# Both rotation products of a local attention moved to VectorE, the squares taken from PSUM, and the copy of the rows left out

## The chip, the cores and the metric

The kernel runs on one core of a Trainium2 chip. The metric is the device time of one execution in microseconds (us). Five engines run side by side, each through its own list of instructions in order, and wait for one another on counters: TensorE (matrix products, PE in the rows, its weight loads PEld), VectorE (DVE), ScalarE (ACT), GpSimd (POOL) and SyncE (SP, transfers).

## The reference

The whole computation is a four-layer network on x of shape (4, 256, 128) with a cross-attention and a feed-forward block in each layer. The change touches the feed-forward block of layer 0, which is itself a two-layer network with local attention. For each batch and layer it computes, cut to what matters:

```python
h = shift_token(x)
q, k, v = jnp.split(h @ wqkv, 3, axis=-1)          # 256 x 512 each, 8 heads of 64
q = l2norm(q) * qs
k = l2norm(k) * ksc
q = q * cos * scale + rotate_half(q) * sin * scale
k = k * cos / scale + rotate_half(k) * sin / scale
o = local_attention(q, k, v)                       # windows of 64, looking one window back
x = x + o @ wo
h = layernorm(shift_token(x)) * lg + lb
a, g = jnp.split(h @ w1 + b1, 2, axis=-1)
x = x + (a * gelu(g)) @ w2 + b2
```

The norms are applied after the rotation in the kernel: the rotation is linear, so the rows are multiplied by cosine and sine first, and the factors from the sums of squares come later.

## The kernel before, in words

The function `local_layers` handles eight pieces, i = 0 to 7 (two layers of four batches of 256 rows). The attention of a piece has four pairs of heads, and `PairAttention` is a pipeline over steps s with one pair per step: scores on TensorE, masks with a row minimum on VectorE (L283), exponentials on ScalarE (L247), normalisation on GpSimd (L308), transposes on TensorE (L194), copies of these on VectorE (L292) and ScalarE (L259), products with the values on TensorE (L207). Each engine's order is written out by hand: in each step a hook `between(s, part)` is called at parts 0, 1, 2, and a table in it says at which step, counted from the piece's first pair, which part of the piece's other work is issued. Four steps make a piece.

The front of a piece, at steps -5 to -1, overlaps with the attention of the piece before. TensorE transposes the rows (L602), ScalarE and VectorE copy them shifted (L710, L793), and `project_qk(i, t)` multiplies half t (128 rows) with the weights of q and k into two PSUM banks (L617). Both halves and the values (`project_v`, L626) use the same two banks in turn, so each projection waits until the banks are read. In the kernel before, for each half:

- `rows` on ScalarE copies the two banks to SBUF (L718) and then squares the copy (L720),
- `times_cos` on VectorE waits for that copy, multiplies the banks with the cosine table (L801) and frees the banks,
- `times_sin` on GpSimd multiplies the copy with the sine table, in two instructions because the halves of a head are exchanged (L768), and `add_sin` adds the two products (L775),
- VectorE sums the squares of both halves (L805), clips and scales the sums (`norms_in`, L809), ScalarE takes logarithm and exponential of them (L580, L581), VectorE refines that and multiplies k with it (L819).

The order in the engines' lists around it: on VectorE, the normalisation of the MLP rows of the piece three earlier (`norm_out`, L847 and L850), first cosine product, a copy of transposed probabilities (L292), second cosine product, the masks of the next pair, both sums of squares, L809, L292, the MLP's multiplication (`multiply`, L855). On ScalarE: exponentials, `rows` of half 0, copies of the attention (L235, L259), `rows` of half 1, the copy of the transposed MLP rows (`copy_h`, L733), exponentials of the next pair, the gate (a table load L737, L740, a table load L742). On TensorE: transposes of the MLP rows (L661), second projection, transposes and values of a pair, the MLP's hidden layer (`hidden`, L674), scores, the MLP's output projection (`project_mlp`, L682), projection of the values. The hidden layer and its gate exist beside pieces 3 to 7, since piece i - 3 is then in its MLP; beside pieces 0 to 2 there is none.

Of the kernel before, what the change touches and what calls it, by code (L numbers as in the profile page):

```python
# [17 lines left out]
ALU = mybir.AluOpType  # L18
ACT = mybir.ActivationFunctionType
# [3 lines left out]
P = 128  # L23
NT = S // P
# [3 lines left out]
DH = 64  # L28
H16, H8 = 16, 8
# [508 lines left out]
def local_layers(net):  # L538
# [1 line left out]


    nc = net.nc
    (dve_link, act_link, cleared, zT_turned, zT_ready, qk_ready, rows_copied, squares_ready, cos_done, summed, sin_ready, front_var,
     front_seed, added, rotated, qk_turned, q_copied, k_copied, v_ready, v_copied, o_ready, z_ready, shifted, mlp_var,
     mlp_seed, rows_ready, hT_turned, hT_ready, gate_in, gated, hidden_ready, mlp_ready, z_done, *att) = net.signals(43)
    m = net.local
    half = slice(D // 2, D)
    HPS = H8 // 2
    S0, T0, PV, MLP, FRONT = 0, 2, 4, 5, 6
    FRONT_COLS, MLP_COLS = slice(0, 16 * NT), slice(16 * NT, 16 * NT + NT)  # L550

    def layer(i):
        return i // B

    def weights(i):
        return net.wf[layer(i)]
# [16 lines left out]
    def slot(s, part, step, at):  # L573

        i, rest = divmod(s - step, HPS)
        return i if rest == 0 and 0 <= i < SLOTS and part == at else None

    def seed(act, link, cols, var_ready, i, seed_ready):
        act.wait_ge(var_ready, i + 1)
        link(nc.scalar.activation(net.lnv[:, cols], net.veps[:, cols], ACT.Ln))  # L580
        nc.scalar.activation(net.seed[:, cols], net.lnv[:, cols], ACT.Exp, scale=-0.5).then_inc(seed_ready, 1)  # L581
# [11 lines left out]
    with nc.Block() as block:  # L593
        @block.tensor
        def _(pe):
# [9 lines left out]
            def project_qk(i, t):  # L605
                if t == 0:
                    pe.wait_ge(zT_ready, 2 * (i + 1))
                    if i >= 1:
                        pe.wait_ge(k_copied, NT * i)
                    if i % B == 0:  # L610
                        pe.wait_ge(net.wf_loaded, net.wf_count * (layer(i) + 1))
                        if i == 0:
                            pe.wait_ge(cleared, 2)
                else:
                    pe.wait_ge(cos_done, NT * i + t)
                for part in range(2):
                    last = nc.tensor.matmul(net.ps[:, FRONT + part, :], m["hT"][:, i % 2, t * P:(t + 1) * P],  # L617
                                            weights(i)["qkv"][:, part * BANK:(part + 1) * BANK], start=True, stop=True)
                last.then_inc(qk_ready, 1)

            def project_v(i):
                pe.wait_ge(cos_done, NT * (i + 1))
                if i >= 3:
                    pe.wait_ge(hidden_ready, len(HC) * (i - 2))
                for t in range(NT):
                    nc.tensor.matmul(net.ps[:, FRONT + t, :], m["hT"][:, i % 2, t * P:(t + 1) * P], weights(i)["qkv"][:, 2 * BANK:3 * BANK],  # L626
                                     start=True, stop=True).then_inc(v_ready, 1)
# [36 lines left out]
            def hidden(i):  # L664
                pe.wait_ge(hT_ready, i + 1)
                f = i + 3
                if f < SLOTS:
                    pe.wait_ge(cos_done, NT * (f + 1))
                else:
                    pe.wait_ge(q_copied, NT * SLOTS)  # L670
                    pe.wait_ge(k_copied, NT * SLOTS)
                for c, (c0, cn) in enumerate(HC):
                    for part in range(2):
                        last = nc.tensor.matmul(net.ps[0:cn, MLP + c, part * S:(part + 1) * S],  # L674
                                                weights(i)["w1"][:, part * HID + c0:part * HID + c0 + cn], m["hnT"][:], start=True, stop=True)
                    last.then_inc(gate_in, 1)
# [28 lines left out]
        def _(act):  # L705
# [3 lines left out]
                act.wait_ge(zT_turned, i + 1)  # L709
                nc.scalar.copy(m["hT"][0:D // 2, i % 2, :], net.ps[0:D // 2, FRONT, 0:S]).then_inc(zT_ready, 1)  # L710

            def rows(i, t):
                act.wait_ge(qk_ready, NT * i + t + 1)
                if i >= 1:
                    act.wait_ge(sin_ready, NT * (i - 1) + t + 1)
                    act.wait_ge(summed, NT * (i - 1) + t + 1)
                src = net.ps[:, FRONT:FRONT + 2, :].rearrange("p b n -> p (b n)")
                nc.scalar.copy(m["qk"][:, t, :], src).then_inc(rows_copied, 1)  # L718
                act.wait_ge(rows_copied, NT * i + t + 1)
                nc.scalar.activation(m["squares"][:, t, :], m["qk"][:, t, :], ACT.Square).then_inc(squares_ready, 1)  # L720

            def copy_q(i, t):
                act.wait_ge(qk_turned, 2 * (NT * i + t) + 1)
# [19 lines left out]

            def between(s, part):
                for step, at, piece in ((-5, 2, columns), (7, 2, lambda i: seed(act, link, MLP_COLS, mlp_var, i, mlp_seed)),
                                        (-4, 0, lambda i: rows(i, 0)), (-4, 2, lambda i: rows(i, 1)), (8, 2, copy_h), (9, 0, gate),
                                        (-3, 2, lambda i: seed(act, link, FRONT_COLS, front_var, i, front_seed)), (-2, 2, copy_v),
                                        (-2, 2, lambda i: copy_q(i, 0)), (-1, 0, lambda i: copy_q(i, 1))):
                    i = slot(s, part, step, at)
                    if i is not None:  # L750
                        piece(i)
# [5 lines left out]

        @block.gpsimd
        def _(pool):
            def times_sin(i, t):  # L760
                pool.wait_ge(rows_copied, NT * i + t + 1)
                if i >= 1:
                    pool.wait_ge(added, NT * (i - 1) + t + 1)
                x = m["qk"][:, t, :].rearrange("p (a h d) -> p a h d", a=2, d=DH)
                y = m["sin"][:, t, :].rearrange("p (a h d) -> p a h d", a=2, d=DH)
                sin = net.sin_t[:, layer(i), t, :, :]
                for a, b in ((0, 32), (32, 0)):
                    last = nc.gpsimd.tensor_tensor(y[:, :, :, a:a + 32], x[:, :, :, b:b + 32],  # L768
                                                   sin[:, :, a:a + 32].unsqueeze(2).to_broadcast([P, 2, H8, 32]), ALU.mult)
                last.then_inc(sin_ready, 1)  # L770

            def add_sin(i, t):
                pool.wait_ge(sin_ready, NT * i + t + 1)
                pool.wait_ge(cos_done, NT * i + t + 1)
                nc.gpsimd.tensor_tensor(m["rot"][:, t, :], m["rot"][:, t, :], m["sin"][:, t, :], ALU.add).then_inc(added, 1)  # L775

            def between(s, part):
                for step, at, piece in ((-4, 0, lambda i: times_sin(i, 0)), (-4, 2, lambda i: add_sin(i, 0)), (-4, 2, lambda i: times_sin(i, 1)),
                                        (-3, 0, lambda i: add_sin(i, 1))):
                    i = slot(s, part, step, at)  # L780
                    if i is not None:
                        piece(i)
            attn.pool(nc, pool, between, first, steps)

        @block.vector
        def _(dve):
# [5 lines left out]
                dve.wait_ge(zT_turned, i + 1)  # L792
                nc.vector.tensor_copy(m["hT"][half, i % 2, 1:S], net.ps[half, FRONT, 0:S - 1]).then_inc(zT_ready, 1)  # L793

            def times_cos(i, t):
                dve.wait_ge(rows_copied, NT * i + t + 1)
                if i >= 1:
                    dve.wait_ge(qk_turned, 2 * (NT * (i - 1) + t + 1))
                x = net.ps[:, FRONT:FRONT + 2, :].rearrange("p a (h d) -> p a h d", d=DH)
                y = m["rot"][:, t, :].rearrange("p (a h d) -> p a h d", a=2, d=DH)  # L800
                nc.vector.tensor_tensor(y, x, net.cos_t[:, layer(i), t, :, :].unsqueeze(2).to_broadcast([P, 2, H8, DH]), ALU.mult).then_inc(cos_done, 1)  # L801

            def sum_squares(i, t):
                dve.wait_ge(squares_ready, NT * i + t + 1)
# [60 lines left out]

            def between(s, part):
                for step, at, piece in ((-5, 2, columns), (7, 0, add_output), (-1, 0, lambda i: copy_k(i, 1)), (7, 2, norm_in), (8, 0, norm_out),
                                        (-4, 0, lambda i: times_cos(i, 0)), (-4, 2, lambda i: times_cos(i, 1)),
                                        (-3, 0, lambda i: sum_squares(i, 0)), (-3, 0, lambda i: sum_squares(i, 1)), (-3, 0, norms_in),
                                        (9, 2, multiply), (-2, 0, norms_out), (-2, 0, lambda i: norm_k(i, 0)), (10, 0, add_mlp),  # L870
                                        (-2, 2, lambda i: norm_k(i, 1)), (-2, 2, lambda i: copy_k(i, 0))):
                    i = slot(s, part, step, at)
                    if i is not None:
                        piece(i)
# [1354 lines left out]
```

## Time and profile before

| | us |
|---|---|
| median of three runs | 1195.1 |
| lowest and highest run | 1193.78, 1196.55 |
| profiled execution, device time | 1194.01 |
| profiled execution, span of the trace | 1192.2 |
| TensorE busy | 996.9 (84%) |
| VectorE busy | 726.0 (61%) |
| ScalarE busy | 585.0 (49%) |
| GpSimd busy | 313.7 (26%) |

The span is the time between the first and the last instruction in the trace, and the device time is that of the same execution. The busy times are sums over the whole span, whose stages have different limits. The eight fronts lie between about 190 and 430 us. The granted clock is TensorE's, as a share of full speed (2.4 GHz); it has two levels, 1.2 and 2.4 GHz, and its mean over this span is 0.921.

### The profile page before, as it was taken

To read this page: it belongs to the slowest core of one execution; us is meant where nothing else is said; L and a number is where in the kernel's file an instruction comes from. 1 tells how busy PE (TensorE), PEld (TensorE's weight loads), DVE (VectorE), ACT (ScalarE), POOL (GpSimd) and SP (SyncE) were. 2 spreads that over 40 slices of the span, in tenths; PEclk is the share of its full clock that TensorE was granted. 3 is DMA by queue.
4 is the path that set the end of the run, shared out by engine and by line. 5 is a ranking of instruction groups with operands and counts; after the bars stand their busy time and mean duration, and the time that the engine had idled before them with its cause. 6 is when DMAs were issued, how large, how long until landed. Compare 5 with 4: busy or idle time off the path is not lost. (4 is left out here: it accounts for less than half of the span.)

```text
span 1192.2 us, 19931 instructions
## 1 busy us (share of the span) xinstructions
PE 996.9 (84%) x6488; PEld 699.9 (59%) x6488; DVE 726.0 (61%) x2681; ACT 585.0 (49%) x1546; POOL 313.7 (26%) x454
## 2 busy tenths in 40 slices
PE   3999995678787886599999899996999983785698
PEld 2777772345555565357567577574777752474368
DVE  3676664566777663467275474673756579687641
ACT  2776773456767674256265364562333312373312
POOL 0433333455555520024043042241000020000071
PEclk9999998789999998699899899997999985887799
DMA  8200000000000000500000000000000040000000
GB/s 290 90 2 1 1 2 1 1 1 1 1 1 2 1 1 1 228 1 2 0 0 0 0 0 0 0 0 1 1 1 2 1 159 0 1 1 21 1 1 18
DMA packets 15014, 24.81 MB, mean 21 GB/s; under 512 B 2220, under 2 KB 12503, under 8 KB 14168
## 3 DMA queue, kind: packets, MB, share of 16 engines
q1 hardware_dynamic: 14936, 23.86, 5.7%
q8 instruction: 38, 0.62, 0.2%
q14 instruction: 40, 0.33, 0.1%
HBM read 23.33 MB, written 0.52 MB: 20 GB/s over the span
## 5 line engine op out<-in xcount | busy, mean ns | idle before, releaser
L308 POOL TENSOR_SCALAR arena<-arena,recip 128x256 f32<-128x256 f32 (+3 forms) x384 | 199.5, 533 | 485.2 <-DVE recip L268 485.1
L247 ACT ACTIVATE arena<-arena,negmax 128x256 f32<-128x256 f32 (+3 forms) x384 | 208.5, 544 | 119.5 <-DVE negmax L283 119.1
L194 PE MATMUL ps<-ident,arena 128*128 128x128 f32 x960 | 158.1, 286 | 21.6 <-DVE arena L292 12.2
L194 PEld LDWEIGHTS ps<-ident,arena 128*128 128x128 f32 x960 | 106.9, 143 | 83.9 <-issue 49.4
L182 PE MATMUL ps<-arena 64*128 64x256 f32 (+2 forms) x1024 | 136.6, 387 | 7.0 <-DVE negmax L283 5.9
L207 PE MATMUL ps<-arena 128*64 128x128 f32 (+1 forms) x1536 | 134.5, 311 | 0.0
L283 DVE CUSTOM_DVE_ANT_0 arena<-ps,kmask_all 128x512 f32<-128x512 f32 x128 | 86.9, 689 | 32.9 <-PE ps L182 31.7
L182 PEld LDWEIGHTS ps<-arena 64*128 64x128 f32 x1024 | 84.5, 188 | 37.4 <-issue 21.9
L207 PEld LDWEIGHTS ps<-arena 128*64 128x64 f32 x1536 | 86.4, 137 | 33.3 <-issue 18.3
L292 DVE COPY arena<-ps 128x512 f32<-128x512 f32 (+1 forms) x128 | 83.4, 651 | 13.8 <-PE ps L194 13.7
L283 DVE CUSTOM_DVE_ANT_0 arena<-ps,mask 128x256 f32<-128x256 f32 x128 | 49.0, 421 | 63.7 <-PE ps L182 41.0
L259 ACT COPY arena<-ps 128x512 f32<-128x512 f32 (+1 forms) x128 | 71.3, 557 | 16.4 <-PE ps L194 14.0
L1203 ACT ACTIVATE arena<-ps 128x512 f32<-128x512 f32 x72 | 42.9, 597 | 70.4 <-PE ps L1169 70.4
L1179 PEld LDWEIGHTS ps<-experts,arena 128*128 128x128 f32 x576 | 67.0, 192 | 8.1 <-issue 8.1
L247 ACT ACTIVATION_READ_ACCUMULATOR arena<-arena,negmax 128x1 f32 x384 | 71.8, 187 | 0.0
L1179 PE MATMUL ps<-experts,arena 128*128 128x128 f32 x576 | 67.1, 275 | 0.0
L1169 PE MATMUL ps<-arena,experts 128*128 128x512 f32 x144 | 66.5, 607 | 0.0
L120 DVE COPY arena<-ps 128x512 f32<-128x512 f32 x40 | 27.7, 692 | 55.9 <-PE ps L112 55.9
L1226 DVE SCALAR_TENSOR_TENSOR arena<-ps,arena 128x512 f32<-128x512 f32 x72 | 48.9, 690 | 20.8 <-ACT arena L1203 19.6
L235 ACT COPY arena<-ps 128x256 f32<-128x256 f32 (+1 forms) x128 | 39.4, 308 | 31.9 <-PE ps L207 31.8
L1035 PE MATMUL ps<-ident,arena 128*128 128x128 f32 x56 | 11.9, 373 | 50.5 <-DVE arena L99 50.5
L120 ACT COPY arena<-ps 128x512 f32<-128x512 f32 x44 | 25.8, 586 | 57.6 <-PE ps L112 51.4
(306 smaller groups left out, 1701.6 us busy)
## 6 DMA issues: line engine op xcount, KB each, us to landing
experts<-in_fc SPq DMA_DIRECT2D x1, 2304.0 KB, 8.9
experts<-in_proj SPq DMA_DIRECT2D x1, 2304.0 KB, 13.5
experts<-in_inter SPq DMA_DIRECT2D x1, 2048.0 KB, 9.4
experts<-in_output SPq DMA_DIRECT2D x1, 2048.0 KB, 14.1
arena<-in_L_ffn_wqkv SPq DMA_DIRECT2D x2, 768.0 KB
rows<-in_rows SPq DMA_DIRECT2D x1, 1090.0 KB, 6.2
arena<-in_L_xattn_Wkv SPq DMA_DIRECT2D x1, 1024.0 KB, 8.6
arena<-in_L_ffn_w SPq DMA_DIRECT2D x2, 341.0 KB
```

Of the source, the lines that this page charges most:

```text
L120: copy(out, net.ps[:, (j + first) % banks, :]).then_inc(emptied[which], 1)
L182: done = nc.tensor.matmul(self.scores(s, j)[:, self.cols[i] + a:self.cols[i] + b], self.qT(where, j, qt), self.kT(where, j, a, b), start=T ...
L194: last = nc.tensor.transpose(net.ps[:, self.turn_bank + u % 2, dst:dst + P], net.probs[:, u % 4, src:src + P], net.ident[:])
L207: last = nc.tensor.matmul(net.ps[DH * j:DH * (j + 1), self.out_bank, q:q + n], self.v(where, j, k), net.probsT[:, (2 * p + j) % 4, at:at + ...
L247: nc.scalar.activation(x, x, ACT.Exp, bias=net.negmax[:, u % 4, i:i + 1], scale=-1.0, accum_out=net.sums[:, u % 4, i:i + 1]).then_inc(self ...
L259: nc.scalar.copy(net.probsT[:, u % 4, 0:self.width], net.ps[:, self.turn_bank + u % 2, 0:self.width]).then_inc(self.act_copied, 1)
L283: nc.vector.tensor_tensor_reduce(out=net.probs[:, u % 4, c], in0=self.scores(s, u % 2)[:, c], in1=self.mask[:, c], scale=self.scale(where, ...
L292: nc.vector.tensor_copy(net.probsT[:, u % 4, 0:self.width], net.ps[:, self.turn_bank + u % 2, 0:self.width]).then_inc(self.dve_copied, 1)
L308: nc.gpsimd.tensor_scalar(x, x, net.recip[:, u % 4, i:i + 1], 1.0, ALU.mult, ALU.mult).then_inc(self.normed, 1)
L1169: nc.tensor.matmul(net.ps[:, c, :], net.fc[:, e, c * P:(c + 1) * P], zT[:, j * BANK:(j + 1) * BANK], start=True, stop=True).then_inc(fc_re ...
L1179: last = nc.tensor.matmul(net.ps[:, 4 + v % 2, t * P:(t + 1) * P], hid[:, v % 2, c, t * P:(t + 1) * P], net.proj[:, e, c, :], start=c == 0 ...
L1226: nc.vector.scalar_tensor_tensor(hid[:, g % 2, c, :], net.ps[:, c, :], 0.0, relu[:, c, :], ALU.max, ALU.mult).then_inc(hid_ready, 1)
```

## The change

The sine products move from GpSimd to VectorE and read PSUM, behind the cosine product, as one function `rotate`. ScalarE's copy goes; it squares the banks in PSUM, after the second sine product. The banks are free for the next projection when the squares are done (`squares_ready` in place of `cos_done`). GpSimd keeps the addition. Places in the engines' lists stay.

```diff
             def project_qk(i, t):
 ...
-                    pe.wait_ge(cos_done, NT * i + t)
+                    pe.wait_ge(squares_ready, NT * i + t)
 ...
             def project_v(i):
-                pe.wait_ge(cos_done, NT * (i + 1))
+                pe.wait_ge(squares_ready, NT * (i + 1))
 ...
             def hidden(i):
 ...
-                    pe.wait_ge(cos_done, NT * (f + 1))
+                    pe.wait_ge(squares_ready, NT * (f + 1))
 ...
-            def rows(i, t):
-                act.wait_ge(qk_ready, NT * i + t + 1)
+            def squares(i, t):
+                act.wait_ge(sin_ready, NT * i + t + 1)
                 if i >= 1:
-                    act.wait_ge(sin_ready, NT * (i - 1) + t + 1)
                     act.wait_ge(summed, NT * (i - 1) + t + 1)
-                src = net.ps[:, FRONT:FRONT + 2, :].rearrange("p b n -> p (b n)")
-                nc.scalar.copy(m["qk"][:, t, :], src).then_inc(rows_copied, 1)
-                act.wait_ge(rows_copied, NT * i + t + 1)
-                nc.scalar.activation(m["squares"][:, t, :], m["qk"][:, t, :], ACT.Square).then_inc(squares_ready, 1)
+                nc.scalar.activation(m["squares"][:, t, :], net.ps[:, FRONT:FRONT + 2, :].rearrange("p b n -> p (b n)"),
+                                     ACT.Square).then_inc(squares_ready, 1)
 ...
-            def times_sin(i, t):
-                pool.wait_ge(rows_copied, NT * i + t + 1)
-                if i >= 1:
-                    pool.wait_ge(added, NT * (i - 1) + t + 1)
-                x = m["qk"][:, t, :].rearrange("p (a h d) -> p a h d", a=2, d=DH)
 ...
             def add_sin(i, t):
                 pool.wait_ge(sin_ready, NT * i + t + 1)
-                pool.wait_ge(cos_done, NT * i + t + 1)
 ...
-            def times_cos(i, t):
-                dve.wait_ge(rows_copied, NT * i + t + 1)
+            def rotate(i, t):
+                dve.wait_ge(qk_ready, NT * i + t + 1)
                 if i >= 1:
                     dve.wait_ge(qk_turned, 2 * (NT * (i - 1) + t + 1))
+                    dve.wait_ge(added, NT * (i - 1) + t + 1)
                 x = net.ps[:, FRONT:FRONT + 2, :].rearrange("p a (h d) -> p a h d", d=DH)
                 y = m["rot"][:, t, :].rearrange("p (a h d) -> p a h d", a=2, d=DH)
-                nc.vector.tensor_tensor(y, x, net.cos_t[:, layer(i), t, :, :].unsqueeze(2).to_broadcast([P, 2, H8, DH]), ALU.mult).then_inc(cos_done, 1)
+                nc.vector.tensor_tensor(y, x, net.cos_t[:, layer(i), t, :, :].unsqueeze(2).to_broadcast([P, 2, H8, DH]), ALU.mult)
+                y = m["sin"][:, t, :].rearrange("p (a h d) -> p a h d", a=2, d=DH)
+                sin = net.sin_t[:, layer(i), t, :, :]
+                for a, b in ((0, 32), (32, 0)):
+                    last = nc.vector.tensor_tensor(y[:, :, :, a:a + 32], x[:, :, :, b:b + 32],
+                                                   sin[:, :, a:a + 32].unsqueeze(2).to_broadcast([P, 2, H8, 32]), ALU.mult)
+                last.then_inc(sin_ready, 1)
```

## Rows read from the trace of the kernel before

**Rows 1.** Busy times by stretch, piece 4: bounds, length, busy (instructions), granted clock, transfers.

```profile
core 0: us, PE busy (x) PEld busy (x) DVE busy (x) ACT busy (x) POOL busy (x), PEclk, DMA share, GB/s
303.10:334.50 31.40, 24.65 (x167) 16.66 (x167) 22.57 (x78) 21.52 (x59) 16.14 (x22) 1.00 0.00 1
```

**Rows 2.** Waits, 195 to 470 us: total us, times, longest.

```profile
PE ps L617 <- DVE arena L801: 10.9, 8, 2.4
...
PE ps L674 <- ACT arena L733: 7.8, 6, 1.5
```

**Rows 3.** Instructions by line, 190 to 440 us: busy us, mean ns, idle before.

```profile
L768 POOL TENSOR_TENSOR experts<-arena,sin_t 128x512 f32<-128x512 f32 x32 | 40.2, 1280 | 46.9 <-ACT arena L718 46.9
...
L775 POOL TENSOR_TENSOR arena<-arena,experts 128x1024 f32<-128x1024 f32 x16 | 37.7, 2355 | 0.2
...
L801 DVE TENSOR_TENSOR arena<-ps,cos_t 128x1024 f32<-128x1024 f32 x16 | 19.6, 1224 | 34.9 <-ACT arena L718 34.7
...
L720 ACT ACTIVATE experts<-arena 128x1024 f32<-128x1024 f32 x16 | 16.9, 1057 | 0.5
L718 ACT COPY arena<-ps 128x1024 f32<-128x1024 f32 x16 | 16.1, 1004 | 23.8 <-PE ps L617 23.8
...
L823 DVE COPY arena<-ps 128x512 f32<-128x512 f32 x16 | 11.1, 691 | 27.8 <-PE ps L638 27.8
```

**Rows 4.** Timeline of piece 4: start us, length us, instruction, idle before it.

```profile
308.51 0.43 DVE L850 TENSOR_TENSOR z_padded<-z_padded,rows 128x256 f32<-128x256 f32 x1
...
308.97 1.22 DVE L801 TENSOR_TENSOR arena<-ps,cos_t 128x1024 f32<-128x1024 f32 x1
...
310.25 1.99 PE L617 MATMUL ps<-arena 128*128 128x512 f32 x4 [1.28 <-DVE arena L801]
...
313.32 1.23 DVE L801 TENSOR_TENSOR arena<-ps,cos_t 128x1024 f32<-128x1024 f32 x1 [2.59 <-ACT arena L718]
314.28 0.55 ACT L733 ACTIVATE arena<-ps,cols 128x256 f32<-128x256 f32 x1
...
314.88 2.86 PE L674 MATMUL ps<-arena 128*128 128x256 f32 x12 [1.52 <-ACT arena L733]
...
315.74 2.34 DVE L805 TENSOR_REDUCE ssq<-experts 128x16 f32<-128x1024 f32 x2
...
316.68 1.28 ACT L737 ACT_TABLE_LOAD   x1
...
317.56 2.33 POOL L775 TENSOR_TENSOR arena<-arena,experts 128x1024 f32<-128x1024 f32 x1
...
317.98 1.19 ACT L740 ACTIVATE arena<-ps,cols 128x256 f32<-128x256 f32 x3
...
318.11 1.82 DVE L809 TENSOR_SCALAR veps<-ssq 128x32 f32<-128x32 f32 x1
...
320.39 1.24 DVE L855 SCALAR_TENSOR_TENSOR arena<-ps,cols,arena 128x256 f32<-128x256 f32 x3
```

**Rows 5.** Timeline of piece 2.

```profile
243.79 1.45 PE L617 MATMUL ps<-arena 128*128 128x512 f32 x3
...
246.51 1.22 DVE L801 TENSOR_TENSOR arena<-ps,cos_t 128x1024 f32<-128x1024 f32 x1 [1.77 <-ACT arena L718]
...
250.85 1.23 DVE L801 TENSOR_TENSOR arena<-ps,cos_t 128x1024 f32<-128x1024 f32 x1 [2.59 <-ACT arena L718]
...
255.29 2.35 POOL L775 TENSOR_TENSOR arena<-arena,experts 128x1024 f32<-128x1024 f32 x1
...
255.65 2.04 DVE L809 TENSOR_SCALAR veps<-ssq 128x32 f32<-128x32 f32 x1
```

**Rows 6.** The instructions of L809: least, median and most ns, first and last start.

```profile
L809 DVE TENSOR_SCALAR veps<-ssq x8: 870/1836/2039, 205.2 to 414.4; 128x32 f32<-128x32 f32 x8
```

**Rows 7.** Timeline: the second projection of pieces 3 and 7.

```profile
278.43 3.37 PE L617 MATMUL ps<-arena 128*128 128x512 f32 x4 [1.28 <-DVE arena L801]
...
404.95 3.60 PE L617 MATMUL ps<-arena 128*128 128x512 f32 x4 [1.28 <-DVE arena L801]
```

**Rows 8.** Busy times over the second projection of piece 7, columns as above.

```profile
404.90:408.60 3.70, 3.65 (x6) 1.48 (x7) 0.53 (x2) 0.22 (x2) 3.70 (x4) 0.54 0.01 2
```

More of the change, by code:

```diff
@@ L542, in local_layers @@
     nc = net.nc
-    (dve_link, act_link, cleared, zT_turned, zT_ready, qk_ready, rows_copied, squares_ready, cos_done, summed, sin_ready, front_var,
+    (dve_link, act_link, cleared, zT_turned, zT_ready, qk_ready, squares_ready, summed, sin_ready, front_var,
      front_seed, added, rotated, qk_turned, q_copied, k_copied, v_ready, v_copied, o_ready, z_ready, shifted, mlp_var,
-     mlp_seed, rows_ready, hT_turned, hT_ready, gate_in, gated, hidden_ready, mlp_ready, z_done, *att) = net.signals(43)
+     mlp_seed, rows_ready, hT_turned, hT_ready, gate_in, gated, hidden_ready, mlp_ready, z_done, *att) = net.signals(41)
     m = net.local
@@ L745, in between @@
                 for step, at, piece in ((-5, 2, columns), (7, 2, lambda i: seed(act, link, MLP_COLS, mlp_var, i, mlp_seed)),
-                                        (-4, 0, lambda i: rows(i, 0)), (-4, 2, lambda i: rows(i, 1)), (8, 2, copy_h), (9, 0, gate),
+                                        (-4, 0, lambda i: squares(i, 0)), (-4, 2, lambda i: squares(i, 1)), (8, 2, copy_h), (9, 0, gate),
                                         (-3, 2, lambda i: seed(act, link, FRONT_COLS, front_var, i, front_seed)), (-2, 2, copy_v),
@@ L759, in _ @@
         def _(pool):
-            def times_sin(i, t):
-                pool.wait_ge(rows_copied, NT * i + t + 1)
-                if i >= 1:
-                    pool.wait_ge(added, NT * (i - 1) + t + 1)
-                x = m["qk"][:, t, :].rearrange("p (a h d) -> p a h d", a=2, d=DH)
[L765 to L770, printed above, removed]
             def add_sin(i, t):
                 pool.wait_ge(sin_ready, NT * i + t + 1)
-                pool.wait_ge(cos_done, NT * i + t + 1)
                 nc.gpsimd.tensor_tensor(m["rot"][:, t, :], m["rot"][:, t, :], m["sin"][:, t, :], ALU.add).then_inc(added, 1)
             def between(s, part):
-                for step, at, piece in ((-4, 0, lambda i: times_sin(i, 0)), (-4, 2, lambda i: add_sin(i, 0)), (-4, 2, lambda i: times_sin(i, 1)),
-                                        (-3, 0, lambda i: add_sin(i, 1))):
+                for step, at, piece in ((-4, 2, lambda i: add_sin(i, 0)), (-3, 0, lambda i: add_sin(i, 1))):
                     i = slot(s, part, step, at)
@@ L867, in between @@
                 for step, at, piece in ((-5, 2, columns), (7, 0, add_output), (-1, 0, lambda i: copy_k(i, 1)), (7, 2, norm_in), (8, 0, norm_out),
-                                        (-4, 0, lambda i: times_cos(i, 0)), (-4, 2, lambda i: times_cos(i, 1)),
+                                        (-4, 0, lambda i: rotate(i, 0)), (-4, 2, lambda i: rotate(i, 1)),
                                         (-3, 0, lambda i: sum_squares(i, 0)), (-3, 0, lambda i: sum_squares(i, 1)), (-3, 0, norms_in),
```

## The prediction

> **What bounds the kernel now.** The page comes first: TensorE is the busiest engine, but no engine is busy throughout, so what an instruction is worth has to be read from its own stage. The change touches only the local stage (from about 190 us on, eight pieces i = 0 to 7, one per batch and layer). The busy times by stretch come second [rows 1]. The reader is to see that a full piece takes 31.4 us (piece 4), that no engine fills it (TensorE 24.7, VectorE 22.6, ScalarE 21.5, GpSimd 16.1 us of 31.4), and that GpSimd, which the change relieves most, is the least busy. So the stage is a chain of hand-overs, and what counts is its latency. The waits come third [rows 2]: TensorE waits for the cosine product (L801) and for ScalarE's transposed rows (L733, ahead of the hidden layer), not for GpSimd. The timeline of piece 4 comes last [rows 4]; I walk through it twice, once as it is and once with the change.
>
> As it is: VectorE ends the normalisation of the MLP rows at 308.94 (L850) and does the first cosine product to 310.19. That frees the two banks, and TensorE does the second projection, 310.25 to 312.24. ScalarE copies it, the second cosine ends at 314.55, and ScalarE squares; behind the squares in its queue stands L733, which releases the hidden layer at 314.88. VectorE does masks and sums of squares, reaches L809 at 318.11 and spends 1.82 us there, then L292 and the multiplication L855, which ends at 321.63. TensorE's MLP projection and the rest of the piece follow that.
>
> L809 works on 32 columns, so 1.82 us is not its work. GpSimd's addition L775 began at 317.56 and ended at 319.89; L809 ended at 319.93. In piece 2 the addition ended at 257.64 and L809 at 257.69 [rows 5]. So L809 is held until GpSimd's addition ends. Its own work lies between nothing and the 0.87 us of its shortest [rows 6]; I take 0.2, for so few columns.
>
> **The change, part by part.** *Removed from ScalarE:* the copy, 1.00 us, 16 times; the squares then read PSUM. No row has a square from PSUM; the copy from PSUM (1.00) and the square from SBUF (1.06) are the two bounds [rows 3], and I take 1.01. *Removed from GpSimd:* two sine products of 1.28 us per half; its addition of 2.36 us stays. That work is off the path (GpSimd is busy for half of a piece, and neither of the two waits is for it), so its removal saves nothing by itself. What it moves is the addition, which can start earlier and so no longer hold L809. *Added to VectorE:* the two sine products of 128x512 from PSUM. No row has them. The nearest is a copy of 128x512 from PSUM, 0.69 us (L823); the cosine product, 1.22 us for twice the columns, gives 0.61 as lower bound, and GpSimd's 1.28 is the upper one. I take 0.69, because per column it is the same engine, source and type. VectorE's instructions overlap a little (two L805 take 2.34 us), so cosine and both sines take 1.14 + 0.61 + 0.69 = 2.44 us.
>
> *Moved:* the bank is now free after the squares, and in the code these wait for the second sine product. From finished projection to free banks it was 1.01 + 1.22 plus hand-overs, 2.3 us; it becomes 2.44 + 1.01 plus hand-overs, 3.55 us. Behind the waiting squares in ScalarE's queue stand two copies that nobody waits for yet, and in the second half L733, the exponentials and the gate. Behind the rotation in VectorE's queue stand masks, sums, L809, L292 and L855. TensorE's own queue holds the hidden layer behind the second projection. No transfer is issued here.
>
> The walk with the change, from the same 308.94. First rotation 308.97 to 311.41; first squares to 312.46; second projection 312.52 to 314.51 (was 310.25 to 312.24); second rotation 314.54 to 316.98; second squares to 318.03; L733 takes 0.55, so the hidden layer starts at 318.63 (was 314.88), 3.75 us later.
>
> From there two paths run to the end of L855. On VectorE: reciprocal and masks 1.2 us (from the end of the second L801 to L805, 314.55 to 315.74), sums 2.34, at L809 at 320.5. GpSimd's second addition starts after the second rotation and a pair of normalisations, at about 317.9, and ends at 320.2, so L809 no longer waits. L855 could begin at 321.2. On ScalarE: after L733 come four exponentials, 1.85 us (end of L733 to L737), the table load 1.30 and the gate 1.19: it ends at 322.9, and the third multiplication, 0.45 us, at 323.35. The gate is later; L855 ends at 323.35 instead of 321.63. **+1.7 us a piece**: 3.75 lost, about 2 given back by L809's wait and by the slack the gate had.
>
> TensorE's MLP projection follows L855, and what comes behind it (projection of the values, transposes, copies) follows TensorE, so the 1.7 us stay. ScalarE is later still (its seeds by 3.7 us), but the rotated rows are ready before the copy of the values, which follows TensorE. This holds for pieces 3 to 7. In pieces 3 and 7 the second projection already took 3.37 and 3.60 us instead of 1.99 [rows 7], of which L809 took up a part: it waited there only 0.87 us, the least of its eight [rows 6], so L855 was late by some 0.4 and 0.7 us before the change. I count +1.3 and +1.0 there. Sum: 3 x 1.7 + 1.3 + 1.0 = **+7.4 us**.
>
> Pieces 0 to 2 have no hidden layer behind the rotation, so only VectorE's path counts. In piece 2 VectorE stood idle 1.77 us for ScalarE's copy. The first rotation can start at 245.3, when the projection is done, and ends at 247.7, when the cosine did; the squares delay the second projection by 1.05 and the second rotation ends at 253.3 instead of 252.08; with masks and sums L809 starts at 256.9 and takes 0.2 instead of 2.04, ending at 257.1 instead of 257.69 [rows 5]. That is -0.6; the same walk for pieces 0 and 1 gives -0.4 each. **-1.4 us**.
>
> **The clock.** TensorE now idles from 308.97 to 312.5 before the second projection, where it had 1.3 us. In pieces 3 and 7 that short wait went with a slower projection, 3.37 and 3.60 us [rows 7], in piece 7 at a granted clock of 0.54, nearly all at the lower level, 1.2 GHz [rows 8]; in piece 4 the clock did not fall. Bounds: nothing, or 1.4 to 1.6 us in each of five pieces, up to 8 us, since this time the projection has no stall to hide in. With idle time more than doubled I take three of five, **+4.5 us**. The Trainium skill ("TensorE: Matmul & The Clock Gate", section on HAM oscillation) says that a wait repeated in each tile can throw the engine back to half rate each time. By that rule all five pieces pay, and the sum would be 3.5 us higher.
>
> Sum: 7.4 - 1.4 + 4.5 = +10.5 us on the profiled execution's 1194.0 (its span is 1192.2), so 1204.5. The median of the runs shown, 1195.1, lies 1.1 above it; I forecast **1205.6 us** for the median.
>
> On L809: the Trainium skill ("SBUF — State Buffer", section on the two separate sides) says that GpSimd and VectorE share a port pair under an exclusive lock, which VectorE wants in a two-port mode or with two SBUF operands. The trace agrees for L809 (0.04 and 0.05 us after the addition's end). By it the new products, with one operand in PSUM, are not held by the additions; were they, the second rotation would wait from 314.54 to about 315.1, 0.6 us a piece.
>
> **Rivals.** *Faster:* L809's wait is worth more than the longer chain in all pieces, as in piece 2. Then the stage loses about 0.6 us in each of eight pieces: 1195.1 - 5 = 1190. For it speaks the wait itself, 0.87 to 2.04 us a piece [rows 6]; against it that pieces 3 to 7 start the rotation behind L850 in both cases, so both halves lose 2.4 us together. It decides from the point where two halves cost under 1.6 us more, that is, products at about half the 0.69 us. 0.06.
>
> *Same:* the gate's lateness stays under its slack. Had the hidden layer come no more than 2.8 us later, VectorE's path would lead, with +0.8 us a piece and 0.4 and 0.1 in pieces 3 and 7: 2.4 + 0.5 - 1.4 is +1.5 us, with no fall of the clock 1196.6. For it speaks that only 1 us of 3.75 is missing. 0.09.
>
> *Much slower:* the sines, read in runs of 32 columns, cost VectorE what they cost GpSimd, 1.28 each. Then each half loses another 1.2 us, a piece 2.4 more and the stage 8 x 2.4, about 19: 1225. Against it speaks that the cosine, read in runs of 64 with a repeated table, costs 1.22 for 1024. 0.05.
>
> *L809 is slow in itself:* then the first three pieces lose 1.8 us each against what I count, and the five 0.7 more, 8.9 in all: 1214.5. Against it speak its ends with the addition's. 0.03. The forecast keeps 0.77.
>
> **How the numbers follow.** A difference under 0.2%, 2.4 us, can't be told from none in runs that spread by 2.8 us. Slower: 0.77 + 0.05 + 0.03 = 0.85; same 0.09; faster 0.06. The forecast's own range: without any fall of the clock 1195.1 + 6.0 = 1201, with it in all five 1195.1 + 14.0 = 1209, and 1 us either side for the square and the overlap: 1200 to 1210. For 8 in 10 it reaches to 1197 below, into the case without a difference, and to 1213 above, for a further fall in the hidden layer behind the second gap (314.5 to 318.6, with little work in it).
>
> **What would show it.** The three products take 2.4 to 2.5 us together and the squares 1.0; L809 shrinks to 0.2 us; TensorE waits some 3.5 us ahead of the second projection, and for L733 over 2.5 us; L855 waits for the gate in pieces 3 to 7; the second projection takes over 3 us in three or more of them; a full piece takes 33 to 34.5 us, pieces 0 to 2 no more than before. The forecast is wrong if L809 keeps its wait, if L733's lateness does not reach L855, or if the pieces get longer without these waits.

## The result, and the profile after

The changed kernel is slower: 1214.4 us median of 4 runs (1211.9 to 1216.4), against 1195.8 (1193.8 to 1198.2, 4 runs) for the kernel before on the same chip. The ratio is 1.0153, 95% interval 1.0126 to 1.0181: 18.5 us more, where 10.5 were forecast, and just above the range. The profiled execution took 1216.4 us with a span of 1214.6 (before 1192.2), and the mean granted clock of TensorE over the span fell from 0.921 to 0.906.

In after's numbering L785 is the cosine, L789 the sines, L716 the squares from PSUM, L759 GpSimd's addition, L799 the former L809, L730 the transposed rows (L733 before), L737 the gate (L740), L840 the normalisation (L850) and L845 the multiplication (L855). TensorE's lines keep their numbers.

The instructions by line, 190 to 460 us (busy us, mean ns of one, idle before), answer to [rows 3]:

```profile
L789 DVE TENSOR_TENSOR experts<-ps,sin_t 128x512 f32<-128x512 f32 x32 | 20.4, 680 | 0.0
L785 DVE TENSOR_TENSOR arena<-ps,cos_t 128x1024 f32<-128x1024 f32 x16 | 19.6, 1225 | 37.1 <-PE ps L617 36.9
L716 ACT ACTIVATE experts<-ps 128x1024 f32<-128x1024 f32 x16 | 16.4, 1024 | 71.5 <-DVE experts L789 71.5
```

All three prices came as estimated: 680 ns for a sine product (0.69 us taken), 1225 ns for a cosine product (1.22) and 1024 ns for a square from PSUM (1.01). GpSimd's 40.2 us of sines [rows 3] are now 20.4 us of VectorE. The instructions of the former L809 (least, median, most ns) answer to [rows 6]:

```profile
L799 DVE TENSOR_SCALAR veps<-ssq x8: 180/181/183, 209.1 to 435.5; 128x32 f32<-128x32 f32 x8
```

Its wait is gone in all eight pieces. The waits, 195 to 480 us (total us, times, longest), answer to [rows 2]:

```profile
PE ps L617 <- ACT experts L716: 25.0, 8, 3.6
PE ps L674 <- ACT arena L730: 11.6, 5, 2.9
DVE arena L845 <- ACT arena L737: 13.2, 14, 3.3
```

TensorE's wait ahead of the second projection went from 10.9 to 25.0 us in eight pieces, and the multiplication waits for the gate. The timeline of piece 4 answers to [rows 4] (times are 8.1 us later here, since earlier pieces are longer too):

```profile
316.65 0.42 DVE L840 TENSOR_TENSOR z_padded<-z_padded,rows 128x256 f32<-128x256 f32 x1
317.11 1.22 DVE L785 TENSOR_TENSOR arena<-ps,cos_t 128x1024 f32<-128x1024 f32 x1
318.25 1.28 DVE L789 TENSOR_TENSOR experts<-ps,sin_t 128x512 f32<-128x512 f32 x2
319.56 1.02 ACT L716 ACTIVATE experts<-ps 128x1024 f32<-128x1024 f32 x1 [3.64 <-DVE experts L789]
320.64 2.81 PE L617 MATMUL ps<-arena 128*128 128x512 f32 x4 [3.53 <-ACT experts L716]
...
324.62 1.28 DVE L789 TENSOR_TENSOR experts<-ps,sin_t 128x512 f32<-128x512 f32 x2
325.94 1.02 ACT L716 ACTIVATE experts<-ps 128x1024 f32<-128x1024 f32 x1 [4.71 <-DVE experts L789]
326.81 2.36 POOL L759 TENSOR_TENSOR arena<-arena,experts 128x1024 f32<-128x1024 f32 x1
...
327.47 4.53 PE L674 MATMUL ps<-arena 128*128 128x256 f32 x12 [2.08 <-ACT arena L730]
...
329.47 0.18 DVE L799 TENSOR_SCALAR veps<-ssq 128x32 f32<-128x32 f32 x1
...
330.37 0.84 ACT L737 ACTIVATE arena<-ps,cols 128x256 f32<-128x256 f32 x2
...
332.04 0.47 ACT L737 ACTIVATE arena<-ps,cols 85x256 f32<-85x256 f32 x1 [0.83 <-PE ps L674]
...
332.54 0.48 DVE L845 SCALAR_TENSOR_TENSOR arena<-ps,cols,arena 85x256 f32<-85x256 f32 x1 [0.79 <-ACT arena L737]
```

Read down to the second projection, this is the walk of the prediction: the products end 2.42 us after they began (319.53), the squares 1.05 later, and TensorE starts after 3.53 us of idling. The addition ends at 329.17, before L799 begins, so it no longer holds it. The new rows are the lengths on TensorE: the projection takes 2.81 us (1.99 before) and the hidden layer 4.53 (2.86 before). The hidden layer's length has a price: the third part of the gate waits 0.83 us for it, and the multiplication waits for the gate. It ends 15.95 us after the normalisation does (333.02 against 317.07), where before it was 12.69 and the forecast said 14.41.

The windows of that piece (bounds, length, busy time and count of PE, PEld, DVE, ACT, POOL, then the granted clock, transfers) say why those are longer. The first line is the whole piece and answers to [rows 1]:

```profile
310.00:344.50 34.50, 27.65 (x165) 18.23 (x166) 23.66 (x83) 19.30 (x57) 11.20 (x18) 0.90 0.00 0
317.10:320.60 3.50, 0.01 (x1) 0.00 (x0) 2.95 (x5) 1.04 (x2) 0.44 (x2) 1.00 0.00 0
320.60:325.40 4.80, 4.75 (x15) 2.18 (x15) 1.92 (x3) 0.63 (x2) 2.64 (x2) 0.64 0.00 0
327.40:332.00 4.60, 4.53 (x14) 3.33 (x15) 3.63 (x7) 3.78 (x12) 2.55 (x3) 0.63 0.02 4
```

TensorE did nothing for 3.50 us; then, while it worked, its granted clock was 0.64: for most of that stretch it ran at 1.2 and not at 2.4 GHz. It idled 2.08 us ahead of the hidden layer, and the clock was 0.63 again. Before, the same piece had a clock of 1.00 [rows 1].

It is so in every full piece, by the lengths. The second projection of pieces 3 to 7 takes 3.78, 2.81, 3.23, 3.57 and 2.94 us; before, it was 1.99 in three of them and over 3 in two [rows 7]. The hidden layer takes 4.20, 4.53, 4.54, 5.49 and 4.54; before, 2.86 in all five. Over the longest (5.49, piece 6) the granted clock is 0.50, the lower level throughout.

Where the time went, by the starts of the pieces in the two traces: pieces 3 to 6 are 35.45, 34.51, 34.97 and 36.46 us long (before 31.46, 31.39, 31.04, 32.62), together +14.9 us of the 22.4 by which the spans differ. Pieces 0 to 2 are 3.9 longer together; of the rest 0.6 lies ahead of piece 0 and 3.0 in piece 7 and behind it.

### The profile page after: what moved, and what is told of

It is laid out like the page before. It is cut to its first block and busy times, and to the rows that moved or that the text cites. A ratio compares the mean times of both kernels' runs of the same rounds, so it can differ in the third digit from the quotient of the medians.

```text
span 1214.6 us, 19890 instructions
## 1 busy us (share of the span) xinstructions
PE 1015.2 (84%) x6488; PEld 709.8 (58%) x6488; DVE 735.6 (61%) x2713; ACT 569.0 (47%) x1530; POOL 274.6 (23%) x422
## 5 line engine op out<-in xcount | busy, mean ns | idle before, releaser
L292 DVE COPY arena<-ps 128x512 f32<-128x512 f32 (+1 forms) x128 | 83.5, 652 | 13.8 <-PE ps L194 13.8
L283 DVE CUSTOM_DVE_ANT_0 arena<-ps,mask 128x256 f32<-128x256 f32 x128 | 49.0, 422 | 63.3 <-PE ps L182 40.2
L617 PE MATMUL ps<-arena 128*128 128x512 f32 x64 | 43.6, 816 | 27.1 <-ACT experts L716 25.0
L235 ACT COPY arena<-ps 128x256 f32<-128x256 f32 (+1 forms) x128 | 39.3, 307 | 29.6 <-PE ps L207 29.5
## 6 DMA issues: line engine op xcount, KB each, us to landing
experts<-in_proj SPq DMA_DIRECT2D x1, 2304.0 KB, 13.4
```

The costliest lines, as they stand in the source:

```text
L283: nc.vector.tensor_tensor_reduce(out=net.probs[:, u % 4, c], in0=self.scores(s, u % 2)[:, c], in1=self.mask[:, c], scale=self.scale(where, ...
L292: nc.vector.tensor_copy(net.probsT[:, u % 4, 0:self.width], net.ps[:, self.turn_bank + u % 2, 0:self.width]).then_inc(self.dve_copied, 1)
```

## The experiments

Two theories of the excess. *The clock:* the chain of hand-overs grew as forecast, and the longer gaps of TensorE threw its clock to the lower level in every piece, twice. *The rivals:* ScalarE's queue, in which the squares now wait for VectorE and hold what is behind them; or VectorE, which has 1.28 us more to do per half. Shares of time by piece below come from one profiled execution each; ratios come from timed runs against the kernel before, 1195.7 or 1195.8 us.

**ScalarE's queue.** The first half's squares are put behind the copies that stood behind them:

```diff
-  (-4, 0, lambda i: squares(i, 0)), (-4, 2, lambda i: squares(i, 1)), ...
+  (-4, 2, lambda i: squares(i, 0)), (-4, 2, lambda i: squares(i, 1)), ...
```

> The changed kernel with one place moved: ScalarE squares the first half behind its two copies of the attention (L235, L259), not ahead of them. It is the control for the next run. Theory (the loss is the chain of rotation, squares, second projection, rotation, squares, plus TensorE's falls of the clock in the two gaps of that chain): nobody waits for these two copies in this stretch, so the time is that of the changed kernel, 1.015 of the kernel before, within 0.004. Rival (ScalarE's queue behind the waiting squares is part of the loss): at least 1.5 us less in each of five pieces, 1.009 or lower.

Measured: 1213.6 us, ratio 1.0127 (1.0082 to 1.0172), clock 0.908, pieces 3 to 6 together 141.5 us against 141.4. What stands behind the first squares costs nothing that shows. The next two kernels start from this one.

**The clock.** TensorE is given products to do in the two gaps: three of 128x512 ahead of the second projection, two ahead of the hidden layer, into a bank of PSUM that is free then. Nobody reads their results; all else is as in the kernel above.

```diff
+ def fill(i, n):
+     for _ in range(n):
+         nc.tensor.matmul(net.ps[:, T0, :], net.ident[:], weights(i)["qkv"][:, 0:BANK], start=True, stop=True)
  def project_qk(i, t):
...
      else:
+         if i >= 2:
+             pe.wait_ge(att[6], HPS * (i - 1))
+             fill(i, 3)
          pe.wait_ge(squares_ready, NT * i + t)
...
  def hidden(i):
+     if i + 3 < SLOTS:
+         fill(i + 3, 2)
      pe.wait_ge(hT_ready, i + 1)
```

> The run before it, with extra products on TensorE whose results nobody reads: three of 128x512 ahead of the second projection of pieces 2 to 7 (3.0 us at full clock, in a gap of 3.5 us), two ahead of the hidden layer of pieces 3 to 7 (2.0 us in a gap of 2 to 2.9 us). They go to a bank that holds nothing live. Theory (of the 3 to 4 us that a piece lost, 1.7 are the chain and the rest is the clock falling to its lower level in the second projection and in the hidden layer): the second projection takes 2.0 us instead of 2.8, the hidden layer 2.9 instead of 4.5, pieces 3 to 6 take 32.5 to 33.3 us instead of 34.5 to 36.5, and the time falls by 6 to 10 us, to 1.007 to 1.011 of the kernel before. Rival (the loss is the longer chain alone, the slow products only fill time that is lost anyhow): pieces stay at 34 us and more, ratio 1.013 to 1.017.

Measured: 1200.3 us (10 runs), ratio 1.0029 (1.0003 to 1.0056), clock 0.930. That is 13.4 us less than the kernel without these products, on the same chip, and more than I expected to get back. Its timeline and window of piece 4 (in the trace each extra product stands as two matmuls):

```profile
310.62 2.74 PE L607 MATMUL ps<-arena,ident 128*128 128x512 f32 x6
...
314.32 1.99 PE L624 MATMUL ps<-arena 128*128 128x512 f32 x4 [0.95 <-ACT experts L725]
...
317.36 1.98 PE L607 MATMUL ps<-arena,ident 128*128 128x512 f32 x4
...
320.32 2.86 PE L683 MATMUL ps<-arena 128*128 128x256 f32 x12 [0.98 <-ACT arena L739]
...
323.73 1.26 DVE L854 SCALAR_TENSOR_TENSOR arena<-ps,cols,arena 128x256 f32<-128x256 f32 x3 [0.69 <-ACT arena L746]
```

```profile
305.10:337.70 32.60, 29.11 (x177) 18.39 (x176) 23.49 (x82) 19.17 (x57) 11.22 (x18) 1.00 0.01 1
```

With L607 in the gaps the clock of the piece is 1.00, the second projection (L624) 1.99 and the hidden layer (L683) 2.86, and it is so in all five pieces, each about 32.6 us. The chain is still the longer one: from the end of the normalisation (310.75) to the end of the multiplication (324.99) it takes 14.24 us, against 14.41 forecast and 12.69 before. So the clock theory holds, and this kernel shows the chain's growth by itself.

**One gap or two.** The same without the products ahead of the hidden layer:

```diff
  def hidden(i):
-     if i + 3 < SLOTS:
-         fill(i + 3, 2)
      pe.wait_ge(hT_ready, i + 1)
```

> The kernel with extra products, of which only the three ahead of the second projection stay; the two ahead of the hidden layer go. It tells the two falls of the clock apart. Theory (each gap has its own fall: the second projection pays 0.8 to 1.6 us and passes it on whole, the hidden layer pays 1.6 us and more, and the third gate and L855 wait for it): second projection 2.0 us, hidden layer 2.9 to 4.5, pieces 3 to 6 at 33 to 34.2 us, between the 32.6 with both and the 34.5 to 36.5 with neither; ratio 1.005 to 1.010. Rival (the fall in the hidden layer only follows from the one before it): with the first gap filled the hidden layer keeps 2.9 us by itself and the ratio is that of both, 1.001 to 1.005.

Measured: 1204.3 us, ratio 1.0074 (1.0048 to 1.0099), clock 0.926. Its timeline of piece 4:

```profile
312.88 1.99 PE L624 MATMUL ps<-arena 128*128 128x512 f32 x4 [0.95 <-ACT experts L723]
...
318.89 4.54 PE L681 MATMUL ps<-arena 128*128 128x256 f32 x12 [2.90 <-ACT arena L737]
```

The projection is back at 1.99 us, but after 2.90 us of idling the hidden layer (L681) takes 4.54 (4.54, 4.54, 4.38, 2.86 and 4.41 in pieces 3 to 7). It falls by itself, not as a consequence of the fall before it, in four pieces of five; in piece 6 it did not, though the wait was 2.90 us as well. By the lengths of pieces 3 to 6, the hidden layer's fall costs 133.7 - 130.4 = 3.3 us, and the lengths with the second projection's fall (the kernel with the first squares moved back) and without differ by 141.5 - 133.7 = 7.8. The hidden layer fell in three of those four pieces here, so one fall is worth 1.1 us; with both gaps open it fell in all four, so 6.7 of the 7.8 belong to the second projection and what follows it. These are lengths from one execution each, and shares by subtraction.

**VectorE's load, without the later banks.** The kernel before, with its two sine products on VectorE instead of GpSimd, still reading ScalarE's copy in SBUF: VectorE has the same work as after the change, but the banks come free with the cosine.

```diff
- (GpSimd)   (-4, 0, lambda i: times_sin(i, 0)), (-4, 2, lambda i: times_sin(i, 1))
+ (VectorE)  (-4, 0, lambda i: times_cos(i, 0)), (-4, 0, lambda i: times_sin(i, 0)),
+            (-4, 2, lambda i: times_cos(i, 1)), (-4, 2, lambda i: times_sin(i, 1)),
```

> The kernel before, with one part of the change: the two sine products move from GpSimd to VectorE, but read ScalarE's copy in SBUF, behind the cosine product; the copy stays, the squares read it, and the banks are free after the cosine product as before. VectorE has as much work as in the changed kernel. Theory (the changed kernel loses because the banks are held through the sines and the squares, and L733 stands behind these): the second projection and the hidden layer start as in the kernel before, L809's wait goes, and the time is 0.2 to 0.5% under the kernel before. Rival (VectorE's 1.3 us more per half are the loss): VectorE's path through masks, sums and L855 ends later by the 2.5 us a piece, slower than before by 0.7% or more.

Measured: 1197.0 us, ratio 1.0003 (0.998 to 1.0025). With VectorE's work as after the change and the banks free as before it, the time is that of before, so this work is not what made the change slower. But the small gain that I expected did not come either. Its timeline of piece 4:

```profile
313.80 1.28 DVE L798 TENSOR_TENSOR experts<-arena,sin_t 128x512 f32<-128x512 f32 x2
...
316.46 2.35 POOL L763 TENSOR_TENSOR arena<-arena,experts 128x1024 f32<-128x1024 f32 x1
...
318.15 1.81 DVE L798 TENSOR_TENSOR experts<-arena,sin_t 128x512 f32<-128x512 f32 x2
...
323.53 0.18 DVE L808 TENSOR_SCALAR veps<-ssq 128x32 f32<-128x32 f32 x1
```

L808 (the former L809) takes 0.18 us, but the second pair of sines begins under GpSimd's addition (to 318.81) and takes 1.81 us instead of 1.28: here the hold has moved from L809 to them. That is so in three of the eight pieces (2, 4 and 5). From normalisation to multiplication it takes 12.78 us, as before (12.69). L809 without its wait is worth 0.55% by the experiment on L809 below; so the work on VectorE, with the hold, takes about as much back.

**Squares first.** The changed kernel with the order inside a half turned round: ScalarE squares as soon as the projection is done, VectorE rotates behind the squares, and the banks come free after the sines. Every instruction is the same.

```diff
- (squares)  act.wait_ge(sin_ready, NT * i + t + 1)
+ (squares)  act.wait_ge(qk_ready, NT * i + t + 1)
- (rotate)   dve.wait_ge(qk_ready, NT * i + t + 1)
+ (rotate)   dve.wait_ge(squares_ready, NT * i + t + 1)
- (project_qk, project_v, hidden)  pe.wait_ge(squares_ready, ...)
+ (project_qk, project_v, hidden)  pe.wait_ge(sin_ready, ...)
```

> The changed kernel with the order turned round: ScalarE squares the banks as soon as the projection is done, VectorE rotates behind it, and the banks are free after the sines. The squares of the first half then run while VectorE still normalises the MLP rows, and L733 is no longer behind the rotation. Theory (the chain between two projections sets the loss, and the gaps it leaves TensorE set the clock): the second projection starts 1.05 us earlier and the hidden layer 1.6 us earlier than in the changed kernel, both gaps are about 1 us shorter, the clock falls less often; ratio 1.004 to 1.010. Rival (VectorE's queue with its 1.2 us more per half sets the loss, the place of the squares does not matter): 1.013 to 1.017.

Measured: 1206.3 us, ratio 1.0086 (1.0061 to 1.0111). Its timeline of piece 4:

```profile
314.55 1.00 ACT L716 ACTIVATE experts<-ps 128x1024 f32<-128x1024 f32 x1
...
318.31 3.12 PE L617 MATMUL ps<-arena 128*128 128x512 f32 x4 [2.48 <-DVE experts L789]
...
325.09 4.51 PE L674 MATMUL ps<-arena 128*128 128x256 f32 x12 [2.03 <-DVE experts L789]
```

The square is done while VectorE is still on the MLP rows, so the gap is 2.48 us instead of 3.53, and 8 us come back. The clock still falls: 3.12 and 4.51 us here; of the five full pieces only piece 5 comes near the full-clock lengths (2.43 and 2.83). How much of the 8 us is the shorter chain and how much the clock was not taken apart.

**L809 by itself.** The kernel before, with nothing of the change; only L809's instruction goes from VectorE to GpSimd, behind the addition that held it.

```diff
- (VectorE)  (-3, 0, norms_in),
+ (GpSimd)   (-3, 0, lambda i: add_sin(i, 1)), (-3, 0, norms_in)
```

> The kernel before, with only L809 (clip and scale of 128x32) moved from VectorE to GpSimd, behind the second addition in its list. Nothing else of the change. It measures what L809's wait was worth by itself. Theory (VectorE stands still behind GpSimd's addition and L292, L855 and the MLP projection follow it): in pieces 3 to 7 L855 begins 1 to 1.9 us earlier and pieces 2 to 7 get shorter by as much; pieces 0 and 1 stay: 6 to 10 us in all, 0.992 to 0.995. Rival (the time is given back, since ScalarE's seeds and its table load come next): within 2 us of before.

Measured: 1189.2 us (10 runs), ratio 0.9945 (0.9917 to 0.9974): faster than both kernels. Its timeline of piece 4:

```profile
317.46 2.37 POOL L780 TENSOR_TENSOR arena<-arena,experts 128x1024 f32<-128x1024 f32 x1
...
318.88 0.55 DVE L292 COPY arena<-ps 128x384 f32<-128x384 f32 x1
319.42 1.24 DVE L855 SCALAR_TENSOR_TENSOR arena<-ps,cols,arena 128x256 f32<-128x256 f32 x3
...
319.93 0.32 POOL L774 TENSOR_SCALAR veps<-ssq 128x32 f32<-128x32 f32 x1
```

The instruction costs GpSimd 0.32 us, and L292 and the multiplication run on VectorE while the addition (to 319.83) still goes. So L809's wait was worth about half a per cent, and could be had without the change.

**The same with the gaps filled.** One product of 128x512, read by nobody, ahead of each of the two gaps of that kernel, and ScalarE's copy of the attention (L235) put ahead of the copy of the rows:

```diff
+             pe.wait_ge(att[9], HPS * (i - 1) - 2)
+             fill(i, PV)
              pe.wait_ge(cos_done, NT * i + t)
...
+     if i + 3 < SLOTS:
+         pe.wait_ge(att[6], HPS * (i + 2))
+         fill(i + 3, T0)
      pe.wait_ge(hT_ready, i + 1)
...
- (-4, 0, lambda i: rows(i, 0))
+ (-4, 1, lambda i: rows(i, 0))
```

> The kernel before with L809 on GpSimd, as in the run that was faster, and with one extra product of 128x512 on TensorE ahead of the second projection of pieces 2 to 7 and one ahead of the hidden layer of pieces 3 to 7, whose results nobody reads. ScalarE takes its copy L235 ahead of the first copy of the rows, so that a bank is free for them; that costs the first cosine product up to 0.3 us. Theory (what the clock takes is worth more than the time of the fills): the second projection stays at 2.0 us in each of these pieces, pieces 3 to 6 take 29.3 to 30.3 us instead of 29.2 to 30.6, and the time is 1 to 5 us under the one with L809 moved alone, 0.990 to 0.994. Rival (fills of 1 us in gaps of 1.3 us only delay): the same as L809 moved alone or slower, 0.994 to 0.998.

Measured: 1186.8 us (1185.4 to 1189.9), ratio 0.992 (0.9894 to 0.9946). Piece 4 as a window, with the clock behind GpSimd's column:

```profile
299.70:328.90 29.20, 26.48 (x170) 17.19 (x170) 20.97 (x77) 21.25 (x59) 16.45 (x23) 1.00 0.00 1
```

Pieces 3 to 6 are now 29.2 us each, with no fall (116.9 us together; without the products 120.8). The two intervals overlap, so as a whole its gain over the kernel without the products is not told apart by the runs; both beat the kernel before and the changed one.

## Why the prediction was wrong

It had the direction and the mechanism, and missed the size: +18.5 us against +10.5, outside the range (1197 to 1213).

**What held.** The prices of the added work (2.42 us against 2.44, squares 1.02 against 1.01). L809 at 0.18 us and no longer held. The wait of 3.53 us ahead of the second projection. The multiplication waiting for the gate. With the clock kept up, the chain of piece 4 takes 14.24 us against 14.41, and the whole kernel is 4.5 us slower by the medians (0.4 to 6.7 by the interval) against +6.0 for the terms without the clock. By pieces 3 to 6 of the traces the chain costs 130.4 - 126.5 = 3.9 us against the 6.4 counted; piece 6 gave nothing, as it was 32.6 us long before already. That relieving GpSimd saves nothing by itself no run shows alone, since none relieves GpSimd without loading VectorE.

**The step that failed** is the term of the clock: "With idle time more than doubled I take three of five, +4.5 us". It is worth 13.4 us by the two kernels that differ in nothing but the filling products. It missed in two ways. The second projection fell in all five pieces, not three. And the hidden layer fell in all five too; I had put that into the upper end of the range alone, "a further fall in the hidden layer", although the walk itself had moved the hidden layer back behind a second gap. There the fall is not free: the third gate waits for it (0.83 us in piece 4). My bound of 8 us for a clock that falls everywhere was thus too low, since it priced only the longer projection; in pieces 3 to 6 the projections' falls cost 6.7 us and the hidden layer's 4.4, while the four projections themselves are only 0.8 to 1.8 us longer than 1.99, 5.4 together. Where the other 1.3 us go was not taken apart.

The Trainium skill ("TensorE: Matmul & The Clock Gate", section on HAM oscillation) says that a wait repeated in each tile can throw the engine back each time. The trace agrees: all five pieces pay, and at two waits of the piece instead of one. The shorter wait of the kernel before, 1.28 us, came back in each of these pieces too, and two of the five paid [rows 7]. By the page I had named a sum 3.5 us higher, and did not take it into the forecast.

**What the list of signs got.** The second projection over 3 us in three or more pieces: three (3.78, 3.23, 3.57), with 2.81 and 2.94 beside them. TensorE's wait for L733 over 2.5 us: mostly not (1.91, 2.08, 2.50, 2.89, 2.21), as the slower work in front of it filled part of the gap. A full piece of 33 to 34.5 us: 34.5 to 36.5. Pieces 0 to 2 no longer than before: 84.2 us together against 80.3.

So the term of -1.4 us for these pieces missed too, with +3.9 in the profiled execution. The forecast put no fall of the clock there. Pieces 0 and 1 as windows, before and after (columns as above):

```profile
191.35:216.48 25.13, 14.75 (x39) 7.03 (x39) 10.90 (x16) 7.10 (x11) 9.64 (x6) 0.64 0.00 1
216.48:242.30 25.82, 17.77 (x87) 9.49 (x85) 16.90 (x55) 15.27 (x47) 15.33 (x20) 0.85 0.00 0
```

```profile
191.99:219.41 27.42, 17.25 (x39) 7.87 (x39) 11.52 (x20) 5.22 (x9) 4.69 (x2) 0.50 0.00 1
219.41:246.79 27.38, 19.62 (x87) 10.65 (x86) 17.44 (x59) 13.19 (x45) 10.46 (x16) 0.75 0.00 0
```

TensorE's granted clock was lower in both, and as many products kept it busy for 2.5 and 1.9 us more. Piece 2, at 0.88 in both traces, is as long as before (29.35 us against 29.33): it gained nothing. How much of the 3.9 us is the clock stays open: pieces 0 and 1 take 51.8 us together in the kernel with the first squares moved back and 48.6 in the one with extra products made from it, whose code is the same there, and no experiment singled them out.

**The rivals.** *Faster* rested on L809's wait. The wait was real and worth 0.55%, but the change paid more for it than it got. *Same* needed the gate's lateness to stay under its slack; the multiplication waited for the gate 14 times, 13.2 us in all. *Much slower* had the sines at 1.28 us; they took 0.68. *L809 slow in itself:* it takes 0.18. Its time, 1214.5, is nearly the one measured, for a reason that it does not hold.

## What to carry to other kernels

When a change lengthens a wait of TensorE inside a stage that repeats, price the clock at every gap that the walk finds, not only at the first, and add what waits behind the slower work; a few products into a free bank, read by nobody, show that price at once and can give it back. Before moving half a rotation to free an engine, look at which instruction the engine really holds up: here one instruction on 32 columns, moved behind the addition that held it, brought 0.55%, and moving the work itself cost 1.5%. Where two engines read the same bank, let the one that comes free first read first: the same instructions in the other order were 8 us faster.

## What the runs showed of the hardware

TensorE's granted clock fell to between 0.50 and 0.66 over the blocks behind gaps of 3.5 us and of 1.9 to 2.9 us in a stage where the engine is otherwise busy for four fifths of the time, in all five full pieces. With products in the gaps, which left under 1 us of idling ahead of each, it stayed at 1.00. The gaps of 1.3 us of the kernel before went either way [rows 7]. So did a longer one: behind 2.82 us of idling in piece 1 the second projection took 3.78 us in the kernel with the first squares moved back and 1.98 in the changed kernel with both gaps filled, which has no extra product before piece 2.

A VectorE product with both operands in SBUF was held while GpSimd added (1.81 us instead of 1.28 for two), and so was L809 [rows 6]. The Trainium skill ("SBUF — State Buffer", section on the two separate sides) has the lock between GpSimd and VectorE for two operands in SBUF or a two-port mode; the held product agrees with it. L292, a copy from PSUM, was not held: with L809 moved to GpSimd it runs wholly under the addition and takes 0.55 us. A product with one operand in PSUM was not held either. In the kernel before, the second cosine product of piece 4 (313.32, 1.23 us, [rows 4]) began under the first half's addition:

```profile
312.02 2.36 POOL L775 TENSOR_TENSOR arena<-arena,experts 128x1024 f32<-128x1024 f32 x1
```

In the changed kernel with both gaps filled, six of the sixteen cosine products began under an addition, and all sixteen took 1.22 to 1.23 us. None of the changed kernel's sine products ran while an addition did.
